# Far scores of an attention unit as three fp32r products behind the transposes, and a new order on VectorE and ScalarE

## The diff under test

The far scores leave the fp32 product. Query and keys are each split into a rounded part (fp32r, made on ScalarE) and a rest (made on VectorE), and three fp32r products are summed. The near scores stay in fp32 and are issued first; then come the transposes, then the far scores. The two heads' masks are separate calls on VectorE with an output split between them; the reciprocal of a unit is taken at that unit's own end instead of in the next unit. Copies of transposed probabilities come first in VectorE's unit. GpSimd no longer waits for ScalarE's latent rows before its second rotation step. New buffers and semaphores are left out below.

```diff
...
                     last = mm(dst[tile], wq_hl1[:, w[tile]], q_lo1[:, :], start=False, stop=True, skip_group_check=True)
                 last.then_inc(a_qgen, 1)
 
-            def scores(b, p, first=False):
+            def near_scores(b, p, first=False):
 
                 u = NP * b + p
                 pe.wait_ge(a_query, u + 1)
+                pe.wait_ge(a_latq, u + 1)
                 if p == 0:
                     pe.wait_ge(k_swapped, 2 * (b + 1))
                 for j in range(2):
                     if not first:
                         pe.wait_ge(a_masked, 2 * u - 1 + j)
-                    for q0, n in ((0, P), (P, S)):
-                        key = (key_t[:, bass.ds(b * S, n)], key_sw[:, bass.ds((b % 2) * S, n)])[j]
-                        last = mm(bank[1 + j][:, q0:q0 + n], query[:, p % 2, j * S + q0:j * S + q0 + P], key,
-                                  start=(q0 == 0), stop=True, skip_group_check=True)
+                    key = (key_t[:, bass.ds(b * S, P)], key_sw[:, bass.ds((b % 2) * S, P)])[j]
+                    mm(bank[1 + j][:, 0:P], query[:, p % 2, j * S:j * S + P], key, start=True, stop=True, skip_group_check=True)
+
+            def far_scores(b, p):
+
+                u = NP * b + p
+                pe.wait_ge(a_late, u + 1)
+                if p == 0:
+                    pe.wait_ge(k_split, 2 * (b + 1))
+                for j in range(2):
+                    cols = bass.ds((b % 2) * 2 * S + j * S, S)
+                    last = three(bank[1 + j][:, P:SCORE], (late_hi[:, p % 2, j, :], late_lo[:, p % 2, j, :]),
+                                 (key_hi[:, cols], key_lo[:, cols]), False, True, skip_group_check=True)
                     last.then_inc(a_score, 1)
 
             def turn_probs(b, p):
...
 
             def attention(b, first=False, last=False):
                 for p in range(NP):
-                    scores(b, p, first and p == 0)
+                    near_scores(b, p, first and p == 0)
                     if first and p == 0:
                         turn_q(B - 1)
                         turn_k(B - 1)
                     if not first or p >= 2:
                         turn_probs(*before(b, p, 2))
+                    far_scores(b, p)
                     if p + 2 < NP:
                         queries(b, p + 2)
                     elif not last:
...
                         last = v.tensor_tensor(q_lo1[0:KW1, col], qn_t1[row, bass.ds(b * P, P)], q_hi1[row, col].bitcast(F32), ALU.subtract)
                 last.then_inc(q_split, 1)
 
-            def masked(b, p):
+            def split_key(b, half):
+
+                dve.wait_ge(k_hi_done, 2 * b + half + 1)
+                src = (key_t[:, bass.ds(b * S, S)], key_sw[:, bass.ds((b % 2) * S, S)])[half]
+                cols = bass.ds((b % 2) * 2 * S + half * S, S)
+                v.tensor_tensor(key_lo[:, cols], src, key_hi[:, cols].bitcast(F32), ALU.subtract).then_inc(k_split, 1)
+
+            def split_late(b, p):
 
                 u = NP * b + p
-                if not isinstance(b, int) or u >= 2:
+                dve.wait_ge(a_late_hi, u + 1)
+                src = query[:, p % 2, :].rearrange("p (j n) -> p j n", j=2)[:, :, P:S]
+                v.tensor_tensor(late_lo[:, p % 2, :, :], src, late_hi[:, p % 2, :, :].bitcast(F32), ALU.subtract).then_inc(a_late, 1)
+
+            def masked(b, p, j):
+
+                u = NP * b + p
+                if j == 0 and (not isinstance(b, int) or u >= 2):
                     dve.wait_ge(a_exp, 2 * (u - 1))
-                for j in range(2):
-                    dve.wait_ge(a_score, 2 * u + j + 1)
-                    carry_wait()
-                    s, o, m = bank[1 + j], scored[:, p % 2, j, :], row_min[:, p % 2, :]
-                    v.tensor_tensor_reduce(out=o[:, 0:P], in0=s[:, 0:P], in1=mask_pad[:, P:2 * P], scale=-SCALE, scalar=3.0e38,
-                                           op0=ALU.add, op1=ALU.min, accum_out=m[:, 2 * j:2 * j + 1])
-                    v.tensor_tensor_reduce(out=o[:, P:SCORE], in0=s[:, P:SCORE], in1=mask_pad[:, :], scale=-SCALE, scalar=3.0e38,
-                                           op0=ALU.add, op1=ALU.min, accum_out=m[:, 2 * j + 1:2 * j + 2]).then_inc(a_masked, 1)
+                dve.wait_ge(a_score, 2 * u + j + 1)
+                carry_wait()
+                s, o, m = bank[1 + j], scored[:, p % 2, j, :], row_min[:, p % 2, :]
+                v.tensor_tensor_reduce(out=o[:, 0:P], in0=s[:, 0:P], in1=mask_pad[:, P:2 * P], scale=-SCALE, scalar=3.0e38,
+                                       op0=ALU.add, op1=ALU.min, accum_out=m[:, 2 * j:2 * j + 1])
+                v.tensor_tensor_reduce(out=o[:, P:SCORE], in0=s[:, P:SCORE], in1=mask_pad[:, :], scale=-SCALE, scalar=3.0e38,
+                                       op0=ALU.add, op1=ALU.min, accum_out=m[:, 2 * j + 1:2 * j + 2]).then_inc(a_masked, 1)
 
             def rotate(b, p):
 
...
 
             def attention(b, first=False, last=False):
                 for p in range(NP):
-                    masked(b, p)
+                    if not first or p >= 2:
+                        keep_pt(*before(b, p, 2))
                     if first and p == 0:
                         keep_k(B - 1)
-                    if not first or p >= 1:
-                        invert(*before(b, p, 1))
-                    if p == 5 and not first:
-                        gate(b - 1, 1)
+                    masked(b, p, 0)
                     if p % 4 in (2, 3) and (not first or p >= 6):
                         split_o(*group(b, p, 4 + p % 4), p % 4 - 2)
-                    if not first or p >= 2:
-                        keep_pt(*before(b, p, 2))
+                    masked(b, p, 1)
                     if p + 2 < NP:
                         rotate(b, p + 2)
                     elif not last:
                         rotate(b + 1, p + 2 - NP)
+                    if p == 5 and not last:
+                        split_q(b + 1, 0)
+                        split_q(b + 1, 1)
+                    if p + 1 < NP:
+                        split_late(b, p + 1)
+                    elif not last:
+                        split_late(b + 1, 0)
                     if last and p == 0:
                         variance(0)
                     if last and p == 2:
                         normed2(0, True)
                     if last and p == 5:
                         variance(1)
+                    if p in (4, 5) and not first:
+                        gate(b - 1, p - 4)
+                    if p in (1, 4) and not last:
+                        split_key(b + 1, p // 4)
+                    invert(b, p)
                     if last and p == NP - 1:
                         normed2(1)
                         low_w(0)
                         low_w(1)
-
-                    if p == 4 and not first:
-                        gate(b - 1, 0)
-                    if p == 5 and not last:
-                        split_q(b + 1, 0)
-                        split_q(b + 1, 1)
 
             def chain(b, n, ins):
 
...
                     gates()
             keep_k(B - 2)
             rotate(0, 1)
+            for half in range(2):
+                split_key(0, half)
+            split_late(0, 0)
             base = step[0]
             attention(0, first=True)
             with dve.Fori(1, B - 1) as b:
                 attention(b)
             attention(B - 1, last=True)
-            invert(B - 1, NP - 1)
             split_h(0)
             low_w(2)
             low_w(3)
...
                 own, other = slice(half * 64, half * 64 + 64), slice(64 - half * 64, P - half * 64)
                 a(key_sw[own, bass.ds((b % 2) * S, S)], key_t[other, bass.ds(b * S, S)], ACT.Copy).then_inc(k_swapped, 1)
 
+            def round_key(b, half):
+
+                if half:
+                    act.wait_ge(k_swapped, 2 * (b + 1))
+                    src = key_sw[:, bass.ds((b % 2) * S, S)]
+                else:
+                    if not isinstance(b, int) or b >= 2:
+                        act.wait_ge(a_score, 2 * NP * (b - 1))
+                    else:
+                        act.wait_ge(s_wout, NP // 2)
+                    src = key_t[:, bass.ds(b * S, S)]
+                a(key_hi[:, bass.ds((b % 2) * 2 * S + half * S, S)], src, ACT.Copy).then_inc(k_hi_done, 1)
+
+            def round_late(b, p):
+
+                u = NP * b + p
+                act.wait_ge(a_query, u + 1)
+                act.wait_ge(a_latq, u + 1)
+                if not isinstance(b, int) or u >= 2:
+                    act.wait_ge(a_score, 2 * (u - 1))
+                src = query[:, p % 2, :].rearrange("p (j n) -> p j n", j=2)[:, :, P:S]
+                a(late_hi[:, p % 2, :, :], src, ACT.Copy).then_inc(a_late_hi, 1)
+
             def latent_rows(b, p):
 
                 u = NP * b + p
...
                     if first and p == 0:
                         keep_q(B - 1)
                     exps(b, p, 0)
```

(30 more changed lines are left out.)

## The computation

```python
x = x + ga * attention(layernorm(x) * (1 + ca) + sa)   # latent attention, 16 heads
#   q = rmsnorm(h @ wq_a.T) @ wq_b.T ; rope on 64 of its columns
#   kv = h @ wkv_a.T ; k, v from rmsnorm(kv_c) @ wkv_b.T ; rope on the shared k_pe
#   scores = where(causal, q k^T * SCALE, min) ; probs = softmax(scores) ; attn = probs v ; @ wo.T
x = x + gb * ffn(layernorm(x) * (1 + cb) + sb)         # 256 -> 1024 -> 256, gelu, sigmoid router
```

## Baseline

| what | value |
|---|---|
| median of 3 runs | 886.65 us (885.96 to 887.05) |
| profiled execution | 885.55 us, span 884.0 us |
| granted TensorE clock | 1.00 of full speed |
| PE busy (share of span) | 857.7 us (97%) |
| VectorE busy | 633.5 us (72%) |
| ScalarE busy | 621.0 us (70%) |
| GpSimd busy | 678.4 us (77%) |
| mask of near, far scores on VectorE, one each (L933, L935) | 287 ns, 420 ns |
| copy of transposed probabilities on VectorE (L954) | 541 ns |
| reciprocal on VectorE (L961) | 173 ns |
| exponentials of 128 and of 256 columns on ScalarE (L1332) | 394 ns, 496 ns |
| GpSimd: three rotation steps (L1535, L1538, L1540) | 734, 725, 732 ns |

### One profiled run, no edit

How to read it: one execution, slowest core, us unless ns; L and a number is a source line. 1 busy time by engine, 2 the same in 40 slices (tenths; PEclk the granted TensorE clock), 3 DMA queues, 4 the chain that set the end, 5 groups by cost and what they waited for, 6 DMA issues and landing times.

```text
span 884.0 us, 23975 instructions
## 1 busy us (share of the span) xinstructions
PE 857.7 (97%) x6856; PEld 782.2 (88%) x6856; DVE 633.5 (72%) x2712; ACT 621.0 (70%) x2108; POOL 678.4 (77%) x881
## 2 busy tenths in 40 slices
PE   5998899999999999999999999999998999999997
PEld 4676799999899998999989999899987999999997
DVE  5888667676676766767667676676767788778875
ACT  3686787787877878778787787877876655566653
POOL 2755888888988889888898888988888276667663
PEclk9999999999999999999999999999999999999999
DMA  9701000000000000000000000000003022211111
GB/s 317 251 2 45 1 2 8 0 6 0 6 6 0 6 0 6 6 0 6 0 6 6 0 6 0 6 6 0 6 1 115 13 60 59 59 54 44 52 46 42
DMA packets 20159, 27.63 MB, mean 31 GB/s; under 512 B 2240, under 2 KB 16320, under 8 KB 19616
## 3 DMA queue, kind: packets, MB, share of 16 engines
q1 hardware_dynamic: 19040, 26.81, 9.7%
q10 hardware_dynamic: 1056, 0.41, 0.2%
q0 software_dynamic: 32, 0.03, 0.1%
HBM read 22.99 MB, written 4.26 MB: 31 GB/s over the span
## 4 chain that ended last, share of the span: by engine, by line
PE 86%; DVE 5%; POOL 4%; issue 2%; ACT 1%; ACTq 0%; POOLq 0%; DVEq 0%
PE bank L588 18%; PE bank L616 10%; PE bank L447 10%; PE bank L448 10%; PE bank L449 9%; PE bank L599 9%; PE bank L567 3%; PE bank L573 3%; PE bank L574 3%; PE bank L568 3%; PE bank L569 3%; PE bank L485 2%; POOL probs L1550 1%; POOL rms_r L1515 1%; PE bank L669 1%
## 5 line engine op out<-in xcount | busy, mean ns | idle before, releaser
L1550 POOL TENSOR_TENSOR probs<-probs,row_inv 128x256 f32<-128x256 f32 (+1 forms) x256 | 209.8, 840 | 30.6 <-DVE row_inv L961 22.9
L1332 ACT ACTIVATE probs<-scored,row_min 128x128 f32<-128x128 f32 (+1 forms) x512 | 226.1, 445 | 1.1
L1342 ACT ACTIVATE pt<-bank 128x384 f32<-128x384 f32 x128 | 62.9, 492 | 117.8 <-PE bank L599 117.8
L933 DVE CUSTOM_DVE_ANT_0 scored<-bank,mask_pad 128x128 f32<-128x128 f32 x256 | 73.4, 287 | 99.3 <-issue 88.7
L1538 POOL TENSOR_TENSOR query<-pe_rot,pe_cos 64x256 f32<-64x256 f32 x128 | 92.8, 725 | 32.1 <-ACT query L1322 26.8
L588 PE MATMUL bank<-key_t,query 128*128 (+2 forms) x512 | 108.6, 335 | 1.7 <-POOL query L1540 1.5
L935 DVE CUSTOM_DVE_ANT_0 scored<-bank,mask_pad 128x256 f32<-128x256 f32 x256 | 107.6, 420 | 0.0
L599 PE MATMUL bank<-ident,probs 128*128 128x128 f32 x768 | 105.6, 274 | 1.5 <-DVE pt L954 1.0
L599 PEld LDWEIGHTS bank<-ident,probs 128*128 128x128 f32 x768 | 90.2, 141 | 17.7 <-POOL probs L1550 5.7
L588 PE MATMUL bank<-key_sw,query 128*128 (+2 forms) x512 | 104.7, 327 | 0.0
L1535 POOL TENSOR_TENSOR pe_rot<-pe_rot,rope 128x256 f32<-128x256 f32 x128 | 93.9, 734 | 9.9 <-DVE pe_rot L946 7.2
(11 more groups left out here) (163 smaller groups left out, 2682.2 us busy)
## 6 DMA issues: line engine op xcount, KB each, us to landing
mod_h<-mod_rows SPq DMA_DIRECT2D x16, 256.0 KB, 3.5
out_x<-f_out SPq DMA_DIRECT2D x15, 256.0 KB, 2.1
x_sb<-in_L_attn_hidden_states SPq DMA_DIRECT2D x3, 1024.0 KB, 15.7
mod_g<-mod_rows SPq DMA_DIRECT2D x16, 128.0 KB, 2.9
gate_a<-mod_rows SPq DMA_DIRECT2D x16, 128.0 KB, 2.9
qn_t<-in_L_ffn_w SPq DMA_DIRECT2D x2, 1024.0 KB, 7.7
wqn_nat<-in_wqn_rows SPq DMA_DIRECT2D x1, 1536.0 KB, 14.2
wmod_late<-in_L_wmod SPq DMA_DIRECT2D x1, 1024.0 KB, 12.2
```

The lines of the kernel that those rows point to most:

```text
L1332: last = a(probs[:, p % 2, j, c], scored[:, p % 2, j, c], ACT.Exp, scale=-1.0, bias=row_min[:, p % 2, n:n + 1], accum_out=row_sum[:, p % 2 ...
L1550: last = g.tensor_tensor(part, part, inv[:, :, t:t + 1].broadcast_to([P, 2, n]), ALU.mult)
```

## Timing with the edit

The kernel now needs 2.9% more time.

The changed kernel took 912.37 us (910.77 to 913.22, 4 runs) against 886.61 us for the kernel before: a ratio of 1.029 (95% interval 1.0275 to 1.0305), so it is slower. The profiled execution spans 910.5 us.

The account below looks back on a forecast made before the run. TensorE alone was taken to bound attention. A saving of about 21 us (ceiling near 866 us) less some 9 us of TensorE waits left a gain of 12 us: predicted 874 us, 8 in 10 between 863 and 892.

Parts of the forecast that it names:

- TensorE saves 0.16 us per unit, a ceiling of 21 us: In attention, far scores as six fp32r products take 0.71 us, saving 0.16 us per unit, about 21 us over 128 units.
- On average all engines still fit, with GpSimd near 4.0 us in a unit of 4.4: Attention units: the mean falls from about 4.6 to 4.4 us, with ScalarE near 4.05 and GpSimd near 4.0 us busy.
- A loop of VectorE and ScalarE through the reciprocal, the masks, the exponentials and the rounding sets the short units, about 0.07 us per unit: Short attention units: this loop takes about 3.8 us with handovers, against 3.70; TensorE waits about 0.07 us per unit.
- The long weighing units give some back: In attention, the long weighing units return part of what the loop costs the short ones; no size given.
- The rest of the far query costs VectorE 0.41 us: In each attention unit, VectorE takes what rounding the far query leaves over, about 0.41 us.
- strongest way to the other side: The loop sets every short attention unit at about 4.2 us, long units cannot catch up: near 896 us; slower overall 0.24.

## Afterwards

### Why the prediction was wrong

The main cause: TensorE's transposes of the probabilities were moved ahead of the far scores, 0.87 us earlier in the unit (a unit is one pair of heads, p=0 to 7 in a batch), and there they wait for GpSimd's division of the probabilities. With about one us of that division left out (the far probabilities stay undivided), the changed kernel fell from 912.4 to 889.7 us and the transposes' idle time, matmul and weight-load queue together, from 37.9 to 0.5 us. With the new order but neither three products nor splits the kernel took 902.1 us; with the transposes and their copy then put back behind the far scores it took 889.8. Taken apart in this way, the place of transposes and copy is worth 12.2 us, the three products with their splits on top of the order cost another 10.3 although TensorE has less to do with them, and the rest of the order 3.8 against 886.0 before: together 26.3. In a batch of the loop the units p=1 and p=5, which wait for the division, lose 1.14 of the 2.31 us lost, and p=6, which waits for the rest of the far query (what its rounding leaves over, taken on VectorE), 0.74.

- *TensorE saves 0.16 us per unit, a ceiling of 21 us.* Right as a saving of work: near scores take 0.44 us and six products 0.71, for 1.31 before.
- *On average all engines still fit, with GpSimd near 4.0 us in a unit of 4.4.* True as an average and the step that failed. It looked at GpSimd's load, which hardly changed (86 to 87 us in 100), and not at when TensorE asks for its result, so the wait for GpSimd stood at nothing in the sum. From the rotated query's arrival to the end of the division GpSimd needed 4.34 us in a unit of the changed kernel, more than a short unit of 3.7 to 3.9 us lasts, so its lead over TensorE runs down in short units. In the kernel before, the division ended on average 0.07 us ahead of the transposes in the second unit of a batch (p=1) and 0.59 us ahead in the sixth (p=5), where it had been 2.2 us ahead in the third (means of twelve batches). The change asks 0.87 us earlier, which is more than either. In the changed kernel the transposes began 0.54 and 0.53 us late there, and 0.56 and 0.58 us are lost in these units. The first rotation step, slowed by 0.12 us beside VectorE's new work, adds to it; why both units lose the same from so different a slack was not taken apart.
- *A loop of VectorE and ScalarE through the reciprocal, the masks, the exponentials and the rounding sets the short units, about 0.07 us per unit.* That was not what limited them: the short units ran at 3.71 to 3.85 us, close to TensorE's 3.70, and in three of the four (p=0, 3 and 7) VectorE still stood waiting 0.4 to 0.7 us for the transposes, between the reciprocal and the copy of this loop. Thinning out GpSimd's division, which is not in the loop, took most of the loss away (22.6 us), though part of that came through a faster rest of the query on VectorE. TensorE lost 0.29 us per unit (2.31 in a batch), four times the 0.07 put down for it, and mostly in other units (p=1, 5 and 6). The loop's six terms as written also add up to 3.5 us, not 3.6; with 0.71 us for the mask of one head, as the table of times before has it, they come to 3.6.
- *The long weighing units give some back.* The opposite: they give time back to GpSimd only behind their transposes, and what GpSimd is late by after the short units falls due at their start. These units, p=1 and p=5, rose by 0.40 and 0.42 us.
- *The rest of the far query costs VectorE 0.41 us.* Mis-sized: 0.69 us on average. It took 0.41 us in the 46 of 128 units in which no GpSimd operation was running as it started, or one that ended within 0.06 us, and 0.86 us on average in the other 82. Together with the splits of the query rows it made the seventh unit (p=6) lose 0.74 us. Taking the rest ahead of those splits gained only 0.08 us of it, as TensorE then waited for the output's rest from the same engine; with GpSimd's work thinned out as well, p=6 came down to 4.66.
- *The sum knew only the steady units.* The first batch lost 5.0 us: its first far scores wait 2.0 us for a rest that comes behind the key splits, and around the end of this wait, at 92.4 us, TensorE's granted clock fell: it was 0.80 from 90 to 95 and 0.86 from 95 to 100 us, where the kernel before kept 1.00. The last batch lost 3.1 us up to its eighth unit, most of it in its fifth unit (6.73 us for 4.30): there TensorE was busy for 2.13 of 4 us, and its granted clock in the next 4 was 0.57 (680 to 684 us). Behind the last unit's scores 4.4 us were lost. VectorE's gating product at p=5 moved to the unit's end; the load of the first feed-forward weights, which waits for it, is issued at 691.76 us, 3.1 us before the last unit's scores, where it was issued 7.3 us before them (665.41 and 672.7). ScalarE then waits for it, and behind ScalarE's list TensorE does (waits of the changed kernel, 640 to 725 us):

```profile
PE bank L459 <- DVE o_lo L1001: 4.6, 2, 3.5
...
ACT wq_hi L1473 <- DMA qn_t<-in_L_ffn_w: 3.0, 1, 3.0
```

That reading comes from the traces; no run put the gating product back alone. The other runs fit it: with the gating product at the unit's end the load was issued 2.6 to 3.8 us before the last unit's scores, and from there to the end it took 214.2 to 215.8 us (six kernels); with it in its old place, 7.2 and 7.3 us before, it took 212.2 and 211.3 (two kernels).

The prediction's strongest way to the other side, that loop at 4.2 us in every short unit, was priced at 896 us and named the wrong engines. With GpSimd's division thinned out, p=1 still loses 0.4 us: TensorE's query product then waits for ScalarE's copy of the latent rows, behind the added rounding and the key swap. What remains open: how the 12.2 us divide between the transposes and their copy on VectorE, and what the place is worth with the three products in, since no run put the transposes back there.

### What to carry to other kernels

When an operation is moved earlier in a list that runs in order, the question is not how busy its producer is but when the producer's last instruction ends: read the slack between that end and the old start in the timeline, in every kind of unit, and compare the shift with the smallest (0.07 and 0.59 us in the two units that then waited, against a shift of 0.87). A wait for a busy engine need not go away when two entries of its list are swapped; here it moved to the next entry, and 0.08 of 0.74 us were gained. Parts of a change can need one another: the transposes moved alone took the kernel before to 950.1 us, and with the rest of the new order around them, without the three products, it took 902.1.

### What the hardware showed unexpectedly

VectorE and GpSimd slow each other. VectorE's subtraction with two inputs in SBUF took 0.41 us where GpSimd's division ended as it started, and 0.93 us beside the division and the rotation step; the rotation step took 0.82 us in the first case and 0.92 in the second, for 0.73 in the kernel before. The lines, from the timeline of the changed kernel:

```profile
393.34 0.41 DVE L959 TENSOR_TENSOR late_lo<-query,late_hi 128x256 fp32r<-128x256 f32 x1
393.52 0.82 POOL L1610 TENSOR_TENSOR pe_rot<-pe_rot,rope 128x256 f32<-128x256 f32 x1 [0.15 <-DVE pe_rot L982]
...
401.40 0.93 DVE L959 TENSOR_TENSOR late_lo<-query,late_hi 128x256 fp32r<-128x256 f32 x1
...
402.00 0.92 POOL L1610 TENSOR_TENSOR pe_rot<-pe_rot,rope 128x256 f32<-128x256 f32 x1
```

VectorE's masks of 256 columns, with one input in PSUM, did not change (420 ns before, 418 after). The Trainium skill, GPSIMD Engine Reference, section 1 (Specifications), says of GpSimd's SBUF interfaces that they are "Shared with VectorE (contention with DVE instructions in a 2-port perf mode or with two SBUF inputs)"; by that rule the trace agrees, with 0.41 against 0.93 us for two inputs in SBUF and no change for one.

In the last unit of attention TensorE was busy for only 1.81 of 5 us, and in the next 5 us its granted clock was 0.66 on average, so part of them at the lower of its two levels of 1.2 and 2.4 GHz; the kernel before kept 1.00 around the end of its attention (670 to 690 us). Windows of the changed kernel:

```profile
695.00:700.00 5.00, 1.81 (x17) 1.61 (x15) 1.92 (x8) 2.09 (x5) 1.84 (x3) 1.00 1.03 377
700.00:705.00 5.00, 4.39 (x22) 4.19 (x22) 3.84 (x12) 3.79 (x12) 2.57 (x3) 0.66 0.13 44
```

Six transposes there took 1.49 us, for 0.82 at 695.29 us. Waiting thus cost twice, once as idle time and once as slower products behind it; how much of the 26 us is the clock was not measured apart.
